# Cross-attention on 8 cores: the order of the work in the engines' queues is changed between the scores and the last product

**Trace summary.** How to read it: one execution, slowest core, us unless ns; L and a number is a source line. 1 busy time by engine, 2 the same in 40 slices (tenths; PEclk the granted TensorE clock), 3 DMA queues, 4 the chain that set the end, 5 groups by cost and what they waited for, 6 DMA issues and landing times.

```text
span 80.9 us, 1341 instructions; the slowest of 8 cores (78.7 to 80.9 us)
## 1 busy us (share of the span) xinstructions
PE 70.7 (87%) x455; PEld 60.2 (74%) x455; DVE 59.0 (73%) x158; ACT 42.3 (52%) x73; POOL 44.7 (55%) x57
## 2 busy tenths in 40 slices
PE   2755999999999999999999747999999599999920
PEld 2553555657779997999999316889999599999920
DVE  0006785962689998897498887899999998499420
ACT  3303307354999225899947999999800052430000
POOL 4013568659587079999999999999920000000000
PEclk9999999999999999999999999999999999999999
DMA  0699999999999349999983000000000000002434
GB/s 4 191 245 287 267 260 324 321 377 301 309 343 327 132 83 324 239 303 292 282 345 152 5 0 0 0 0 0 0 0 8 0 0 0 0 0 83 149 104 130
DMA packets 4191, 12.51 MB, mean 155 GB/s; under 512 B 477, under 2 KB 1527, under 8 KB 3799
## 3 DMA queue, kind: packets, MB, share of 16 engines
q1 hardware_dynamic: 4144, 12.40, 50.3%
q10 hardware_dynamic: 39, 0.01, 0.1%
HBM read 11.49 MB, written 0.92 MB: 153 GB/s over the span
## 4 chain that ended last, share of the span: by engine, by line
PE 47%; DVE 18%; ACT 17%; issue 9%; DMA 5%; DVEq 0%
PE ps L315 14%; PE ps L291 8%; PE ps L293 8%; PE ps L292 8%; DMA vec_rows<-in_vecs 5%; DVE z_stats L741 3%; DVE ps L776 3%; ACT z L550 3%; ACT xt_hi L532 3%; DVE pt_lo L655 3%; DVE p_sum L789 2%; ACT pt_hi L571 2%; ACT z_hi L555 2%; PE ps L449 2%; ACT ps L567 2%
## 5 line engine op out<-in xcount | busy, mean ns | idle before, releaser
L315 PE MATMUL ps<-wkc,wkq 128*128 128x385 f32 x32 | 13.1, 573 | 1.0 <-ACT wkc L522 1.0
L977 POOL TENSOR_TENSOR rt_lo<-raw_t,rt_hi 128x750 fp32r<-128x750 f32 x6 | 10.9, 1841 | 2.1 <-ACT rt_hi L540 2.1
L315 PEld LDWEIGHTS ps<-wkc,wkq 128*128 128x128 f32 x32 | 7.1, 228 | 6.3 <-issue 3.5
L982 POOL TENSOR_TENSOR z_lo<-z,z_hi 125x384 fp32r<-125x384 f32 x12 | 11.7, 1012 | 0.0
L449 PE MATMUL ps<-pt_hi,z_hi 125*128 125x224 f32 x36 | 10.1, 281 | 0.0
L291 PE MATMUL ps<-g_hi,rt_hi 128*125 128x224 f32 x36 | 10.0, 279 | 0.1
L450 PE MATMUL ps<-pt_lo,z_hi 125*128 125x224 f32 x36 | 9.9, 275 | 0.0
L451 PE MATMUL ps<-pt_hi,z_lo 125*128 125x224 f32 x36 | 9.9, 274 | 0.0
L292 PE MATMUL ps<-g_lo,rt_hi 128*125 128x224 f32 x36 | 9.8, 272 | 0.0
L293 PE MATMUL ps<-g_hi,rt_lo 128*125 128x224 f32 x36 | 9.8, 271 | 0.0
L988 POOL TENSOR_TENSOR wvd_lo<-wvd,wvd_hi 128x512 fp32r<-128x512 f32 (+1 forms) x8 | 8.9, 1158 | 0.0
(11 more groups left out here) (112 smaller groups left out, 187.4 us busy)
## 6 DMA issues: line engine op xcount, KB each, us to landing
z<-in_ctx SPq DMA_DIRECT2D x2, 1152.0 KB, 17.6
raw_t<-in_ctx_cols SPq DMA_DIRECT2D x6, 375.0 KB, 14.1
wkq<-in_wkq SPq DMA_DIRECT2D x4, 448.0 KB, 8.2
wvd<-in_wvd SPq DMA_DIRECT2D x4, 448.0 KB, 7.5
wd_rows<-in_wd_rows SPq DMA_DIRECT2D x1, 1024.0 KB, 13.0
x<-in_x SPq DMA_DIRECT2D x2, 448.0 KB, 9.6
x_cols<-in_x_cols SPq DMA_DIRECT2D x1, 896.0 KB, 12.1
out<-x_cols SPq DMA_DIRECT2D x8, 112.0 KB, 2.7
```

Of the source, the lines that this page charges most:

```text
L315: last = nc.tensor.matmul(into, wkq[:, e, at:at + P], wkc[:, e, 0:KD + 1], start=start, stop=stop)
L977: nc.gpsimd.tensor_tensor(rt_lo[b][:, k, :], raw_t[b][:, k, :], rt_hi[b][:, k, :].bitcast(F32), ALU.subtract).then_inc(rt_split, 1)
L982: nc.gpsimd.tensor_tensor(z_lo[b][0:MK, j, :], z[b][0:MK, j, :], z_hi[b][0:MK, j, :].bitcast(F32), ALU.subtract).then_inc(z_split[b], 1)
```

**Timings so far.**

| | us |
|---|---|
| median of 3 runs (lowest to highest) | 83.23 (83.04 to 83.67) |
| profiled execution, its own time | 82.67 |
| its span on the slowest core, core 1 | 80.9 |
| spans of the other cores | 78.7 to 80.1 |
| busy: TensorE / VectorE / GpSimd / ScalarE | 70.7 / 59.0 / 44.7 / 42.3 |

**Task.**

```python
def _layer_norm(x, gamma, beta):
    mu = jnp.mean(x, axis=-1, keepdims=True)
    var = jnp.mean(jnp.square(x - mu), axis=-1, keepdims=True)
    return (x - mu) * jax.lax.rsqrt(var + EPS) * gamma + beta
# x (16, 224, 512), ctx_768 (16, 750, 384), float32
qn = _layer_norm(x, g_q, be_q)
kvn = _layer_norm(ctx_768, g_kv, be_kv)
q = jnp.einsum('bnq,eq->bne', qn, Wq) + bq
k = jnp.einsum('bmk,ek->bme', kvn, Wk) + bk
v = jnp.einsum('bmk,ek->bme', kvn, Wv) + bv
scores = jnp.einsum('bne,bme->bnm', q, k)
attn = jax.nn.softmax(scores, axis=-1)
ctx = jnp.einsum('bnm,bme->bne', attn, v)
return x + jnp.einsum('bne,fe->bnf', ctx, Wd) + bd
```

**Modification.** Nothing is computed differently; only the order within queues and three places in PSUM differ. On TensorE the three `w2` blocks run in one go with `turn_top(1)` before the last step of block 2, `spread_bias(1)` comes after the first half of `context(0, 0)`, and `sum_p(0)` and `spread_rinv(0)` come in the middle of parts of `context(1, ...)`. On VectorE `lo_p` and `add_p` of batch 0 come ahead of all but one `max_p` of batch 1, `join_p(0)` comes after `lo_p(1, 1)`, `lo_w2(0)` ahead of `shift_p(1)`, and the `c` work is ordered anew. On ScalarE `take_bias(1)` comes after `hi_z(1, 2)` and `hi_w2(0)`. On GpSimd `lo_rt(1, 0)` and `lo_rt(1, 1)` come ahead of `rstd_z(0)`, and `lo_wvd(0)` ahead of `rstd_z(1)`.

```diff
-C_PLACES = [[(7, 0), (7, N), (2, 0)], [(4, 0), (4, N), (5, 0)]]
+C_PLACES = [[(2, 0), (2, N), (7, 0)], [(4, 0), (4, N), (5, 0)]]
-RINV_PLACES = [(2, N), (6, 0)]
+RINV_PLACES = [(7, N), (6, 0)]
...
-            def context(b, k):
+            def context(b, k, js=range(MT)):
                 if b == 0 and k == 0:
+                    pe.wait_ge(p_added[0], PF - 1)
+                elif b == 0 and k == KC - 1:
                     pe.wait_ge(bias_row_ready, PB)
-                elif b == 0 and k == KC - 1:
-                    pe.wait_ge(p_added[0], PF - 1)
...
-            for e in range(EC):
-                fold_w2(0, e)
-            turn_top(1)
-            for k in range(1, KC):
+            for k in range(KC):
                 for e in range(EC):
                     fold_w2(k, e)
-                    if k == 1 and e == 1:
-                        spread_bias(1)
-            for k in range(KC):
-                context(0, k)
+                    if k == KC - 1 and e == 2:
+                        turn_top(1)
+            context(0, 0, range(PF))
+            spread_bias(1)
+            context(0, 0, range(PF, MT))
+            context(0, 1)
+            context(0, 2)
+            context(1, 0, range(PF))
             sum_p(0)
-            context(1, 0)
+            context(1, 0, range(PF, MT))
+            context(1, 1, range(PF))
             spread_rinv(0)
-            context(1, 1)
+            context(1, 1, range(PF, MT))
             sum_p(1)
             context(1, 2)
             spread_rinv(1)
... ScalarE
             hi_z(1, 1)
-            take_bias(1)
             normalise_z(1, 4)
             normalise_z(1, 5)
-            exp_p(1, 0)
-            hi_p(1, 0)
-            copy_p(1)
             hi_z(1, 2)
-            for f in range(1, PF):
+            hi_w2(0)
+            take_bias(1)
+            for f in range(PF):
                 exp_p(1, f)
                 hi_p(1, f)
-            for k in range(KC):
-                hi_w2(k)
+                if f == 0:
+                    copy_p(1)
+            hi_w2(1)
+            hi_w2(2)
... VectorE
             for j in range(MT):
                 shift_p(0, j)
-            for j in range(PF):
-                max_p(1, j)
             lo_p(0, 0)
-            for j in range(PF, MT):
+            max_p(1, 0)
+            lo_p(0, 1)
+            add_p(0, 1)
+            lo_p(0, 2)
+            add_p(0, 2)
+            for j in range(1, MT):
                 max_p(1, j)
             bias_p(1)
-            lo_p(0, 1)
-            add_p(0, 1)
+            lo_w2(0)
             for j in range(MT):
                 shift_p(1, j)
-            lo_p(0, 2)
-            add_p(0, 2)
-            join_p(0)
             lo_p(1, 0)
             lo_p(1, 1)
+            join_p(0)
+            lo_p(1, 2)
             add_p(1, 1)
-            lo_p(1, 2)
             add_p(1, 2)
             join_p(1)
+            invert(0)
+            lo_w2(1)
+            lo_w2(2)
             for k in range(KC):
-                lo_w2(k)
-            invert(0)
+                scale_c(0, k)
             dot_c2(0)
+            for k in range(KC):
+                lo_c(0, k)
+            invert(1)
             dot_c2(1)
-            for b in range(PB):
-                for k in range(KC):
-                    scale_c(b, k)
-                for k in range(KC):
-                    lo_c(b, k)
-                if b == 0:
-                    invert(1)
-                    dot_c2(2)
+            dot_c2(2)
+            for k in range(KC):
+                scale_c(1, k)
             dot_c2(3)
+            for k in range(KC):
+                lo_c(1, k)
... GpSimd
             lo_rt(0, 2)
+            lo_rt(1, 0)
+            lo_rt(1, 1)
             rstd_z(0)
-            for k in range(KC):
-                lo_rt(1, k)
+            lo_rt(1, 2)
+            lo_wvd(0)
             rstd_z(1)
-            for e in range(EC):
+            for e in range(1, EC):
                 lo_wvd(e)
```

More of the change, by code:

```diff
@@ L442, in context @@
                     pe.wait_ge(p_added[1], 1)
-                for j in range(MT):
+                for j in js:
                     if k == 0:
@@ L451, in context @@
                     last = nc.tensor.matmul(into, z_lo[b][0:MK, j, cols], pt_hi[b][:, j, :], start=False, stop=j == MT - 1)
-                last.then_inc(c_filled, 1)
+                if js[-1] == MT - 1:
+                    last.then_inc(c_filled, 1)
             def hidden(b, f):
```

**Estimate beforehand.** TensorE was taken to bound the kernel from the scores to the end. Waits of 2.74 plus gaps of 0.7, less 0.3 and 0.2 us left or new, gave 2.9 us: 83.2 - 2.9 = 80.3 us, range 79.3 to 81.9.

**Outcome.** Faster: a run takes 4.3% less time than it did.

| | before | after |
|---|---|---|
| median of the timed runs, us | 83.16 (83.04 to 83.67, 4 runs) | 79.50 (79.30 to 80.46, 4 runs) |
| ratio, 95% interval | | 0.957 (0.948 to 0.966) |
| profiled execution, its own time, us | 82.67 | 80.46 |
| its span on the slowest core, us | 80.9 (core 1) | 78.7 (core 6) |
| TensorE / VectorE busy, us | 70.7 / 59.0 | 70.5 / 55.3 |

The account below looks back on a forecast made before the run.

Parts of the forecast that it names:

- TensorE bounds the kernel from the scores on: From the scores to the end: TensorE's matmuls run back to back except at a few waits, 2.74 us in all.
- the last stage isn't shortened: Last stretch, `hidden`: TensorE is busy 8.04 us of 8.20, and the change doesn't shorten it.
- Two waits of TensorE for GpSimd's low part of the weights: Low part of Wv and Wd: waits of 0.51 and 0.47 us fall, as it ends some 2.2 us earlier.
- TensorE's wait for that maximum: Ahead of `turn_top(1)`, now behind 33 matmuls of `w2`: the 0.95 us wait shrinks to an estimated 0.3 us.
- The join: VectorE's join, 4.42 us beside GpSimd's work, comes when GpSimd is done and should take under half a us.
- TensorE's wait for the first reciprocal: This 0.81 us wait falls, since the sum is there before TensorE turns to it.
- small gaps: About the key sums, TensorE also loses some small gaps, perhaps 0.7 us.
- The second reciprocal: New wait: VectorE gets it only behind `scale_c` and `lo_c` of batch 0, near 65.7; 0.2 us allowed.
- The way to a slower kernel: Batch 1's bias about 2.7 us later; if its chain runs 3 us longer, 84.2 us; slower by over 1% 0.04.

**Why the prediction was right.**

The forecast was 80.3 us (79.3 to 81.9), 2.9 us less; measured were 79.50 us against 83.16, 3.7 less. The main cause is that TensorE, which bounds this part, no longer waits in and behind the product of the folded weights (`w2`): from the first matmul of that product to the end of the last stage (`hidden`) it takes 30.87 us instead of 33.95 on a core at full clock, with the same matmuls. A part of the rest is its clock. Point by point:

- **TensorE bounds the kernel from the scores on, and the last stage isn't shortened.** Right: `hidden` takes 8.30 us in both (the 8.20 of the forecast are a window that began 0.24 us inside it).
- **Two waits of TensorE for GpSimd's low part of the weights (0.51 and 0.47 us) fall.** Right in kind, and the low part came 2.1 us earlier relative to the start of `w2`, as estimated (2.2). They were worth 1.13 us: with GpSimd's old order alone put back, `w2` took 10.05 us instead of 8.92. With GpSimd's new order alone the kernel took 82.93 us against 82.96, as the wait moved on to the second batch's maximum, and 4 to 8 of the eight cores dropped their clock instead of 3 to 7 (the step on the clock below).
- **TensorE's wait for that maximum (0.95 us) shrinks to 0.3.** Right: its row shows 0.16 us, its starts 0.32. All changes but GpSimd's shortened `w2` from 11.46 to 10.05 us, of which 0.23 (by the starts around them) is the two transposes of the bias that moved into `context`, so the rest of the change was worth 1.18 us here. The orders of TensorE, VectorE and ScalarE and the changed places in PSUM (four entries in the diff) weren't tried one by one.
- **The join (VectorE's add of the two halves of the key sum) no longer holds VectorE for 4.42 us, and TensorE's wait for the first reciprocal (0.81 us) falls with 0.7 us of small gaps.** The mechanism was right: with the join alone moved back, behind two low parts of batch 1, the kernel took 81.91 us against 82.96 and the product with the values (`context`) 13.18 us instead of 14.20. The size of the gaps wasn't: 0.81 + 0.7 were put at 1.5 us, and 1.02 was measured.
- **The second reciprocal costs 0.2 us.** Right: by its starts it is 0.22 us (0.33 between two starts where 0.11 is usual), and `context` takes 13.66 us after, which is 13.18 + 0.22 for the transposes + 0.26 for this and what is left over.
- **The way to a slower kernel (the bias of batch 1 comes 2.7 us later, and TensorE waits for what hangs on it) didn't come.** The bias was ready 2.5 us later relative to the start of `w2`, and TensorE was busy for 13.60 of the 13.66 us of `context`.

The pieces are 1.13 + 1.18 + 1.02 - 0.26 = 3.07 us, and the widths show 3.08. They are differences of the same widths, so that they add up is no proof of its own. The forecast's 2.9 came near this by luck in part, because two errors met. The waits in `w2` were read off the idle column (1.93 us), but a matmul there is shown as 0.39 to 0.50 us long and the next one starts 0.23 us after it: by the starts, 45.66 to 46.56 to 47.52 to 48.96 us, they cost 0.67 + 0.73 + 1.21 = 2.61 us, 0.7 more. The guess for the gaps was 0.5 us too high.

**The step that was missing from the sum is the clock.** In the kernel before, 3 to 7 of the eight cores dropped to half the clock for about 3 us behind those waits in each of 13 runs, and in the profiled one a core lost 0.54 us by it, net. With matmuls that nobody needs put ahead of those waits, and nothing else changed, the drop was gone on all cores and the kernel took 81.99 us against 82.96. In the changed kernel no core dropped there (no mean clock was under 0.988 in its four runs, and a drop leaves 0.979 or less). The profile of the slowest core, which I had read, showed a clock of 1.00 throughout; the cores' clocks of 0.973 were on the record and I didn't ask what they were. The drop adds 0 to 0.54 us to the 3.08, by which core is the last one; the 3.7 us of the medians also hold the chance of when the cores begin `w2`, which spread by 2 us in both, and are not split further here. With an interval of 2.8 to 4.3 us, the total by itself would fit 3.08 us without any clock; that the clock costs time rests on the kernel with the added matmuls.

**What to carry to other kernels.**

Waits that stand one behind another on the bounding engine have to be taken away together: GpSimd's new order gained nothing alone (82.93 us against 82.96) and 1.1 us behind the rest. Count such a wait by the starts of the instructions around it, not by the idle column, when the engine is pipelined, and look at the clock of all cores just behind it, as the slowest core may be the one that was spared (here the slowest showed 1.00, five others 0.50 for about 3 us). Put a VectorE operation with both inputs in SBUF where GpSimd is idle or waits, or behind all that others wait for: its cost in the profile (4.42 us for 0.38 us of work) belongs to its place and not to its size.

**What the runs showed of the hardware.**

- **VectorE's add of two SBUF operands waited through several GpSimd instructions, not one.** GpSimd's subtractions of two SBUF operands take 1.02 us and follow each other at 0.97 us. In the kernel before, the join took 3.18 to 4.43 us on the eight cores, so that it waited through three or more of them, and ended 0.24 or 0.25 us after GpSimd's last one on every core. The same was seen on the eight cores with only the join moved (1.93 to 2.87 us), on the eight with the added matmuls (4.43 to 4.49 us) and on the four whose clock was still 1.00 when the join stood ahead of the shifts (2.79 to 2.81 us); in all 28 it had started inside a GpSimd instruction of an unbroken row. The Trainium skill ("SBUF — State Buffer", Summary: rules for kernel authors) has the second one to issue blocked until the first finishes, for a VectorE instruction with two SBUF inputs beside a GpSimd one that reads SBUF; the traces agree on the block, and they show that it lasted for a whole run of back-to-back GpSimd instructions.
- **An add with one operand in PSUM wasn't held.** Core 1 before, in the middle of GpSimd's work and behind its end (59.11 us):

```profile
54.29 0.61 DVE L789 TENSOR_TENSOR p_sum<-ps,p_sum 125x448 f32<-125x448 f32 x1
60.34 0.61 DVE L789 TENSOR_TENSOR p_sum<-ps,p_sum 125x448 f32<-125x448 f32 x1
```

- **The join can go first.** Where it met a gap of GpSimd's, it took 0.38 or 0.39 us. With GpSimd's new order alone it started 0.07 or 0.08 us ahead of a GpSimd instruction, at the end of such a gap, on all eight cores, and it was the GpSimd instruction that took longer, 1.19 to 1.21 us instead of 1.02. Where it started within 0.02 us of the start of a GpSimd instruction of an unbroken row, it took 0.38 us on two cores (and a GpSimd instruction took 1.24 us instead of 1.02) and 1.25 and 1.27 us on two others, one GpSimd instruction's worth. What decides this stays open.
- **Nearly the same waits, two clocks.** In one execution with the join alone moved, core 5 dropped and core 0 didn't, with nearly the same three windows of TensorE busy time ahead of it (0.50, 0.54, 0.06 us and 0.49, 0.51, 0.07 us of 1 us each). Why the one dropped and the other didn't stays open.
